# Closing a stage of a twelve-block decoder kernel: semaphores cleared at the opening of the next stage, one barrier instead of two

**Profiler page.** How to read it: one execution, slowest core, us unless ns; L and a number is a source line. 1 busy time by engine, 2 the same in 40 slices (tenths; PEclk the granted TensorE clock), 3 DMA queues, 4 the chain that set the end, 5 groups by cost and what they waited for, 6 DMA issues and landing times. The chain is left out here.

```text
span 3042.3 us, 67057 instructions
## 1 busy us (share of the span) xinstructions
PE 2813.4 (92%) x24065; PEld 1856.6 (61%) x24065; DVE 1784.0 (59%) x3582; ACT 1511.7 (50%) x2408; POOL 718.8 (24%) x388
## 2 busy tenths in 40 slices
PE   7999999998978799999899999999998788999988
PEld 5555555554757466666456666666666574666678
DVE  3222323322253777786648888888888528888532
ACT  2333233332331588888236666666665333656521
POOL 2332231221000000000006666666665000000000
PEclk9999999999999799999899999999998798999979
DMA  7888878787815999996622222222222383555455
GB/s 219 282 270 252 258 250 254 254 258 229 274 36 192 419 381 385 381 385 243 213 104 68 66 64 66 67 64 66 64 67 68 119 244 100 151 151 147 116 198 186
DMA packets 329007, 578.74 MB, mean 190 GB/s; under 512 B 78641, under 2 KB 264833, under 8 KB 321665
## 3 DMA queue, kind: packets, MB, share of 16 engines
q1 hardware_dynamic: 328857, 576.59, 57.3%
HBM read 395.49 MB, written 181.05 MB: 190 GB/s over the span
## 5 line engine op out<-in xcount | busy, mean ns | idle before, releaser
L1668 POOL TENSOR_TENSOR l2x_sums<-l2x_sums,all_S 128x768 f32<-128x768 f32 (+1 forms) x195 | 474.6, 2434 | 189.4 <-ACT all_S L1992 182.6
L1872 DVE TENSOR_TENSOR all_S<-all_S,l2x_minus 128x1024 f32<-128x1024 f32 x224 | 381.7, 1705 | 1.9 <-ACT l2x_minus L1988 1.9
L1709 PE MATMUL l2x_key_bank<-ahead_ctx,early_nat_out 128*64 128x512 f32 (+1 forms) x1536 | 323.1, 541 | 0.0
L648 PE MATMUL prep_work<-prep_wv,prep_ctxT 128*128 128x512 f32 x688 | 300.3, 594 | 0.1
L1853 DVE TENSOR_TENSOR l2x_tops<-l2x_scores,l2x_tops 128x768 f32<-128x768 f32 (+1 forms) x208 | 223.5, 1074 | 117.8 <-PE l2x_scores L1725 117.8
L1268 DVE TENSOR_REDUCE l3x_rowmax<-l3x_scores 128x1 f32<-128x448 f32 x448 | 263.4, 622 | 39.7 <-PE l3x_scores L1188 38.2
L1343 ACT ACTIVATE l3x_pT<-l3x_turned 128x896 f32<-128x896 f32 x224 | 205.0, 917 | 163.4 <-PE l3x_turned L1196 160.1
L1992 ACT ACTIVATE all_S<-all_S 128x1024 f32<-128x1024 f32 x224 | 213.4, 953 | 97.3 <-DVE all_S L1872 97.3
L1099 ACT ACTIVATE all_S<-all_S,l1x_negmax 128x896 f32<-128x896 f32 x224 | 233.2, 1044 | 48.4 <-DVE l1x_negmax L1045 32.5
L958 PE MATMUL l1x_turned<-all_ident,all_S 128*128 128x128 f32 x1568 | 220.6, 282 | 20.0 <-ACT l1x_pT L1020 13.3
L1740 PE MATMUL l2x_out<-all_S,l2x_values 128*64 128x128 f32 x3136 | 226.2, 285 | 10.9 <-ACT all_S L1992 10.8
(11 more groups left out here) (676 smaller groups left out, 4472.2 us busy)
## 6 DMA issues: line engine op xcount, KB each, us to landing
l1x_bias<-in_fside_Bx16xSxS_dram SPq DMA_DIRECT2D x112, 896.0 KB, 6.8
scratch_k<-prep_kparts SPq DMA_DIRECT2D x84, 672.0 KB, 3.3
l1x_k_half<-scratch_k SPq DMA_DIRECT2D x32, 1568.0 KB, 9.9
keys_k<-scratch_k SPq DMA_DIRECT2D x32, 1176.0 KB, 7.3
l2x_values<-scratch_v SPq DMA_DIRECT2D x112, 256.0 KB, 2.6
scratch_k<-prep_kparts SPq DMA_DIRECT2D x56, 448.0 KB, 4.8
scratch_v<-prep_st_v SPq DMA_DIRECT2D x11, 2048.0 KB, 9.2
scratch_v<-prep_st_v SPq DMA_DIRECT2D x14, 1536.0 KB, 7.2
```

Of the source, the lines that this page charges most:

```text
L648: last = nc.tensor.matmul(w[:, h, :], ctxT[:, k, j * P:(j + 1) * P], wv2[:, k, h * 512:(h + 1) * 512], start=(k == 0), stop=(k == KT - 1))
L1668: nc.gpsimd.tensor_tensor(sums[odd][:, 0:n], sums[odd][:, 0:n], in_memory(u), ALU.add).then_inc(added, 1)
L1709: last = nc.tensor.matmul(keys_ps[u % 2][half * VW:(half + 1) * VW, 0:n], wk_cur[odd][:, k, :], ahead.piece[u // 2][:, k, c:c + n], start= ...
L1872: nc.vector.tensor_tensor(part, part, minus[:, :].unsqueeze(1).to_broadcast([P, blocks_of(u), P]), ALU.add).then_inc(shifted, 1)
```

**Old kernel.**

- time, median of three: 3043.82 us
- the profiled execution: 3044.07 us, span 3042.3 us
- TensorE matmul busy: 2813.4 us, 92% of the span
- VectorE busy: 1784.0 us, 59%
- ScalarE busy: 1511.7 us, 50%
- GpSimd busy: 718.8 us, 24%
- mean granted TensorE clock: 0.962 of full speed

**Computes.**

```python
x = x + xattn0(layernorm(x), ctx)                # cross attention over the 12,544 rows
x = x + attn0(layernorm(x), embeddings)
x = x + ffn0(layernorm(x))                       # 8 experts, 2 chosen, and a shared one
x = x + xattn1(layernorm(x), ctx, bias)          # 16 heads, a bias of 16 x 128 x 12544
x = x + attn1(layernorm(x))                      # state space
x = x + ffn1(layernorm(x))                       # 8 experts
x = x + xattn2(layernorm(x), ctx)                # 16 heads of 64
x = x + attn2(layernorm(x))                      # latent keys and values, causal
x = x + ffn2(layernorm(x))                       # 16 experts
x = x + xattn3(layernorm(x), ctx, ctx, mask)
x = x + attn3(layernorm(x))                      # a window of 64
x = x + ffn3(layernorm(x))                       # 12 experts and a shared one
```

**Change tried.** The clearing and the second barrier go from the closing of a phase. A closing phase puts its semaphores on a list. Each stage, once it has allocated its own semaphores and before its `Block` begins, has GpSimd clear and free all that is on the list. The stage that does so never holds the semaphores that are being cleared. Behind the last stage one clearing and one barrier stay. The stage code itself is as before.

```diff
@@ phase
         ph = Phase(nc, ctx, name)
         yield ph
-    nc.clear_and_free_semaphores(ph.sems)
-    nc.all_engine_barrier()
+    USED.extend(ph.sems)
+
+
+USED = []
+
+
+def clear_used(nc):
+
+    if USED:
+        nc.clear_and_free_semaphores(USED)
+        USED.clear()
...
@@ the same line in each of the stages, just before its Block
         x_loaded, made = ph.sem("x_loaded"), ph.sem("made")
+        clear_used(nc)
         with nc.Block() as block:
...
@@ latent_decoder, the last stage
             stored = ph.sem("stored")
+            clear_used(nc)
             with nc.Block() as block:
                 @block.sync
                 def _(sp):
                     sp.dma_start(out[0], com.x[:, :]).then_inc(stored, 16)
                     sp.wait_ge(stored, 16)
+    clear_used(nc)
+    nc.all_engine_barrier()
```

**Predicted.** Inside stages TensorE was taken to bound the kernel, but the change acts between them, on the path that sets the end. 20 closings of 0.5 to 0.65 us, 10 to 13 us, taken as 11.3 off, gave 3032.5 us, range 3028 to 3039.

**Effect.** The edit hardly moved the run time (-0.47%).

| | before | after |
|---|---|---|
| time, median of six runs | 3041.06 us (3035.58 to 3044.83) | 3026.84 us (3024.37 to 3031.83) |
| the profiled execution | 3044.07 us, span 3042.3 us | 3031.83 us, span 3028.8 us |
| TensorE, VectorE, ScalarE busy, us | 2813.4, 1784.0, 1511.7 | 2812.3, 1783.4, 1512.1 |

The ratio is 0.9953, with a 95% interval of 0.9943 to 0.9964: 14.3 us less, between 10.9 and 17.3. The six runs of before include the three of the opening table (3042.2 to 3044.83 us); the three others took 3035.58 to 3039.93 us. The engines are busy for as long as before to within 1.1 us, so most of the time came out of their idle stretches.

A forecast was written before the change was run, and what follows sets the result against it.

The forecast's parts named there:

- the mechanism: Between stages: 20 closings leave the path that sets the end, as each block needs the whole `x` before; 10 to 13 us.
- the pauses between stages: From the last write of `x` to the next stage's first layer norm operation: twelve gaps, 18.9 us.
- The size of a closing: Where a phase ends: GpSimd's drain (92 ns), clearing (166 ns) and second barrier, together 0.5 to 0.65 us.
- The rest of a pause: Barrier at the end of the `Block`, which stays: about 0.43 us of a gap.
- the step from the saving to a time: Whole kernel: 11.3 us off gives 3032.5 us, with little given back.
- the way to a slower kernel: Stage openings held, or granted clock 0.962 falling by 0.005: about 3046 us; within 0.2% 0.17, slower by over 0.2% 0.05.

**Why the mechanism held and the number came out too high.**

**The main cause: the pauses between stages.** The change took 20 closings out of the path, and the pauses shrank by 11.4 us: 9.7 at the twelve layer norms (18.9 to 9.2 us), 0.7 at the first cross attention and 1.0 before the final store. With four more barriers at each closing of the kernel before, the pauses grew by 30.0 us and the time by 30.7 (26.1 to 35.6). With the barrier put back into the changed kernel, pauses 4.3 us shorter than before gave a time 3.6 us shorter (0.9 to 6.4). Within these intervals time follows the pauses one for one in both directions, because every block waits for the whole `x` of the last one.

**The size of a closing was right.** The forecast took 0.5 to 0.65 us for each of 20 closings and 11.3 us in all. The traces show 0.57 us and 11.4. Where one phase closed, behind the first block's experts, the closing gave back 0.55 us; where three closed, behind the third cross attention, each gave 0.62, above the mean as forecast. It also took a closing apart into GpSimd's drain, its clearing and the second barrier. With the barrier put back alone, it costs 0.34 us; the clearing, done late, makes up the other 0.23. The rest of a pause, the barrier that stays, was put at 0.43 us and is 0.53.

**What failed first: the step from the saving to a time.** The forecast took 11.3 us off 3043.82 us, a median of three runs of a kernel that varies by some microseconds. With three more runs the median was 3041.06, and in two later sets of 15 runs, on two different chips, 3040.43 and 3045.57. From 3041.06 the same saving gives 3029.8 us, inside the forecast range of 3028 to 3039. The measured 3026.84 lies 1.2 us under that range. It took both misses to get there: the measured saving of 14.3 us taken from 3043.82 would have given 3029.5 us, inside the range too. How much of either miss is the spread of the runs stays open.

**What failed second: the saving held the pauses alone, and the clock was only thought of as a loss.** The forecast named a falling granted clock as the way to a slower kernel and priced nothing in the other direction. In the first block's experts the shorter pause left TensorE idle for 3.98 us instead of 5.06 at the opening, and the granted clock over the first 13.3 us of the stage was 0.74 instead of 0.64. That is, a smaller part of the stretch ran at 1.2 GHz and a larger one at 2.4 GHz. The stage lasted 56.3 us inside in both traces, against 57.3 and 57.4. Three extra matmuls at each closing of the kernel before, which keep the pauses (3.8 us longer in all) and break TensorE's idling, brought the clock there to 0.90 and the stage to 54.2 us (one trace, on another chip); four more barriers brought them to 0.62 and 57.6. The barrier put back into the changed kernel, with 4.65 us of idling, gave 0.74 and 56.0. So about 1.0 us of the gain is this stage's clock. The Trainium skill, page TensorE: Matmul & The Clock Gate, section "Part 1: The HAM clock gate", has it that "the default state is throttled, and activity releases the throttle"; the clock of 0.62, 0.64, 0.74, 0.74 and 0.90 behind ever less idling agrees with it. The clock did not rise behind every shortened pause: over its first 13.3 us the second cross attention had 0.85 in both traces before and 0.83 in both after, the latent attention 0.72 and 0.76 before and 0.68 and 0.69 after.

**What stays open.** 11.4 and 1.0 make 12.4 us, inside both measured intervals (14.3 us, 10.9 to 17.3; repeated, 13.1 us, 8.8 to 17.0). A remainder of about 1 to 2 us can't be told from chance. The windowed attention was 2 to 3 us shorter inside in both traces of the changed kernel (31.6 and 31.4 us against 33.5 and 34.7). Its last products ran at a granted clock of 0.92 instead of 0.51, as one stretch of before and one of after show:

```profile
2904.00:2912.00 8.00, 7.42 (x36) 6.88 (x35) 1.29 (x3) 2.23 (x7) 0.00 (x0) 0.51 0.01 2
```

```profile
2895.20:2901.50 6.30, 5.32 (x44) 4.79 (x42) 1.53 (x4) 3.03 (x11) 0.00 (x0) 0.92 0.01 3
```

But this doesn't follow the pauses: the stage was as short, 31.6 us, with four more barriers, and as long, 34.6 us, with TensorE kept at work. It may be chance; the other stages moved by up to 2.5 us between two traces of one and the same kernel.

**The way to a slower kernel did not open.** It was that something hidden behind the second barrier, an instruction or a load not yet there, would hold the openings. All eleven openings behind the first now take 0.52 to 0.54 us. Nor did the mean granted clock fall: it was 0.962 in the profiled execution of both kernels, and 0.962 to 0.965 in the six runs of the changed one. The moved clearing shows in one place. In the third cross attention GpSimd prepares TensorE's first operand. TensorE's first product began 1.00 us behind the layer norm's first operation (at 1528.70 us) in the changed kernel, and 0.54 us behind it (at 1536.01 us) before, first the changed kernel's row, then that of before:

```profile
1529.70 1.12 PE L1723 MATMUL l2x_key_bank<-early_ctx,early_nat_out 128*64 128x512 f32 x2 [1.98 <-POOL early_nat_out L1670]
```

```profile
1536.55 1.12 PE L1709 MATMUL l2x_key_bank<-early_ctx,early_nat_out 128*64 128x512 f32 x2 [2.46 <-POOL early_nat_out L1656]
```

With the barrier put back and only the clearing late, it was 1.00 us again. The stage's length (849.6 and 849.4 us before, 850.9 and 848.4 after) is too scattered to show 0.46 us.

**What to carry to other kernels.**

Between stages where everything waits for one result, each synchronisation of all engines is worth its full time: read the idle stretch from the last write to the next stage's first operation, compare places where a different number of phases close, and multiply. Where only semaphores must be cleared, let one engine do it later beside other work, so long as nothing reuses them before the next meeting of the engines, and look whether that engine feeds the opening. Forecast a saving against the spread of the base: here the median of the unchanged kernel moved between 3040 and 3046 us from one set of runs and one chip to another, about half of what was to be won.

**What the runs showed of the hardware.**

A second barrier costs 0.34 us even when all engines have met just before, and four more in a row 0.36 us each: repeating a meeting makes it no cheaper. A microsecond less of TensorE's idling at one opening (5.06 to 3.98 us) went with a granted clock of 0.74 instead of 0.64 over the next 13.3 us, and 4.65 us of idling with the same 0.74; with three small matmuls in each closing it was 0.90, and a stage of 57.3 us was 3.1 us shorter in the one trace taken.
